# Head 3's below-zero mask straight from the comparison, and one conjunction for all four heads

## Chip, cores and metric

One core of a Trainium2 chip. The metric is device time in microseconds of one execution of the whole program; the median of several runs counts.

## What is computed

Two graph layers over 8192 nodes with 128 features, each behind a layer norm and a relu, each added to its input. `adj` is a random 8192 x 8192 matrix of zeros and ones (about one in a thousand set). The change lies in the first layer, attention with four heads:

```python
h = jnp.einsum('ni,hid->hnd', x, W)
s_dst = jnp.einsum('hnd,hd->hn', h, a_dst)
s_src = jnp.einsum('hnd,hd->hn', h, a_src)
energy = jax.nn.leaky_relu(s_src[:, :, None] + s_dst[:, None, :], negative_slope=0.2)
energy = jnp.where(adj[None] > 0, energy, NEG_INF)
attention = jax.nn.softmax(energy, axis=-1)
h_prime = jnp.einsum('hij,hjd->hid', attention, h)
```

The second layer is two rounds of `relu(h @ w_self.T + (A @ h) @ w_neigh.T)` with the same matrix A.

## The kernel before, in words

The exponential of a leaky relu of a sum s + t is a product of a row part and a column part on either side of zero: one pair of factors where s + t > 0, another where it isn't. So the kernel needs, for each head and each edge, only whether the sum is above zero. Attention then is a product of 0/1 masks with scaled features `X`, kept as a high and a low f16 part, and the row factors are multiplied in at the end.

**Stages.** `input_stage` normalises, projects, finds the row and column terms and begins to pack the matrix into bits (`PK`). `attention_stage` does the masked sums and packs the rest of the matrix beside them. `graph_stage` does the second layer.

**Order in the attention stage.** Eight groups g of 1024 target rows (8 tiles k of 128); within a group 64 blocks n of 128 source nodes. Group 0 and group 7 are written out, groups 1 to 6 are a hardware loop on each engine. For one block:

- VectorE's `unpack` (L606) turns bits of `PK` into edge bytes `AU`: 0x40 (2.0 in fp8) for an edge, else 0. Eight instructions give four blocks.
- `compare` writes one 128 x 1024 fp8 mask per head into `MK`, 2.0 where s + t > 0, else 0. ScalarE does heads 0 to 1 or 0 to 2 (L565, 2.6 on average), VectorE the rest (L618). `MK` has four slots (`SLOTS`), and each has five masks: the four heads and, in place 4 (`HEADS`), head 3's mask below zero. A comparison waits (`masks_free`) until TensorE is through with the block four before.
- VectorE's `mask` then cuts the masks to the edges, two fp8 bytes at a time as 16-bit words: head 3 AND edges (L629), heads 0 to 2 AND edges by one operation with the edges broadcast (L631, waits for ScalarE by `gt_act`), and head 3's below mask as head 3's mask XOR edges (L633), which tells TensorE (`masks_ready`).
- TensorE (`heads_of`, `edges_of`, all recorded at L502) runs ten matmuls for each of the eight tiles: two on the edges, six on heads 0 to 2, two on head 3, above and below. `masks_free` follows. In between it runs the packing matmuls (L137) for strips that POOL loads.

VectorE's order around it, by `step`: mask(n), compare(n+1), then in two of every four blocks four `unpack`s; in groups 1 to 7 twelve `epilogue` operations (L686 to L712) of the group before are put behind blocks 3 to 30. At a group's end `start(g+1)` compares and masks block 0 and compares block 1, then `copy_acc` (L646 to L649) frees TensorE's banks (`ev_dve`). SP loads the next group's row terms `SN` when the last comparisons are done (`load_s_after`), each load broadcasting to 128 partitions.

Where two waits stand ahead of one operation, the code puts a `sem_inc(waited, 1)` in between, which carries them; the epilogue does that in front of each of its operations.

Of the kernel before, what the change touches and what calls it, by code (L numbers as in the profile page):

```python
# [29 lines left out]
ALU = mybir.AluOpType  # L30
# [10 lines left out]
P = 128  # L41
N = 8192
D = 128
NB = N // P
HEADS = 4
# [17 lines left out]
GW = PLANES * P  # L63
XH = HEADS - 1
# [361 lines left out]
def attention_stage(nc, mem, packing, x, srow_dram, x1_dram):  # L426
# [3 lines left out]
    with ExitStack() as ctx:  # L430
        sb = lambda n, s, d: ctx.enter_context(nc.sbuf_tensor(n, s, d))
        sem = lambda n: ctx.enter_context(nc.semaphore(n))
# [8 lines left out]
        waited = sem("waited")  # L441
        s_in = [sem(f"s_in{h}") for h in range(HEADS)]
        unpacked = sem("unpacked")
        gt_act, gt_dve = sem("gt_act"), sem("gt_dve")
        above_ready = sem("above_ready")
        masks_ready = sem("masks_ready")
        masks_free = sem("masks_free")
        acc_done = sem("acc_done")
# [153 lines left out]
        def _(dve):  # L602
# [19 lines left out]
            def mask(g, n):  # L622

                if n % CHUNK == 0:
                    dve.wait_ge(unpacked, g * (2 * NB) + (2 * n + PLANES))
                m = MK[:, n % SLOTS].bitcast(U16)
                edges = AU[:, n // CHUNK % 2, n % CHUNK].rearrange("p r w -> p (r w)")
                dve.wait_ge(gt_dve, g * NB + (n + 1))
                dve.tensor_tensor(m[:, XH], m[:, XH], edges, ALU.bitwise_and).then_inc(above_ready, 1)  # L629
                dve.wait_ge(gt_act, g * NB + (n + 1))  # L630
                dve.tensor_tensor(m[:, 0:XH], m[:, 0:XH], edges.unsqueeze(1).broadcast_to([P, XH, GW // 2]), ALU.bitwise_and)  # L631
                dve.wait_ge(above_ready, g * NB + (n + 1))
                dve.tensor_tensor(m[:, HEADS], m[:, XH], edges, ALU.bitwise_xor).then_inc(masks_ready, 1)  # L633

            def start(g):

                compare(g, 0)
                for n in range(EARLY):
                    mask(g, n)
                    compare(g, n + 1)  # L640
# [11 lines left out]
            def step(g, n, last=False):  # L652

                if n >= EARLY:
                    mask(g, n)
                    if n < NB - 1:
                        compare(g, n + 1)
                if n % CHUNK >= 2:
                    q = n // CHUNK + 1
                    to, q = (g, q) if q < NB // CHUNK else (g + 1, 0)  # L660
                    if q == 0 and last:
                        return
                    if q > 0:
                        for b in range(4):
                            unpack(to, q, 4 * (n % CHUNK - 2) + b)
                    elif n == NB - 1:
                        dve.wait_ge(packing.pk_ready, to * 8 + 9)
                        for b in range(PLANES):
                            unpack(to, 0, b)
# [456 lines left out]
def build(nc, x, adj, W, a, ws0, wn0, ws1, wn1, ident, packw, out):  # L1126
    srow_dram = nc.dram_tensor("srow", (HEADS, N), F32, kind="Internal").ap()
    x1_dram = nc.dram_tensor("x1", (N, D), F32, kind="Internal").ap()
    with ExitStack() as ctx:
        mem = {"PK": ctx.enter_context(nc.sbuf_tensor("PK", [P, OCT, NB, QW], U16))}  # L1130
        with ExitStack() as inner:
            for name, shape, dt in (("X", [P, NB, 2, HEADS, 2 * HC], F16), ("TB", [P, NB, HEADS], F32),
                                    ("NT", [P, NB, HEADS], F32), ("AB", [P, NB, 2 * HEADS], F32),
                                    ("MEAN", [P, D], F32), ("HMAX", [P, 1], F32)):
                mem[name] = inner.enter_context(nc.sbuf_tensor(name, shape, dt))
            packing = Packing(nc, inner, adj, packw, mem["PK"])
            input_stage(nc, mem, packing, x, W, a, ident, srow_dram)
            attention_stage(nc, mem, packing, x, srow_dram, x1_dram)
        graph_stage(nc, mem, ident, ws0, wn0, ws1, wn1, x1_dram, out)
# [27 lines left out]
```

## Time and profile before

| | us |
|---|---|
| median of 3 runs | 2858.78 |
| lowest, highest | 2848.18, 2860.65 |
| the profiled execution | 2864.6 |
| its span | 2862.8 |
| VectorE busy | 2206.0 |
| TensorE matmuls busy | 2599.8 |
| ScalarE busy | 1564.1 |
| mean granted TensorE clock | 0.97 |

Busy time is the time in which an engine has at least one instruction running; start times are microseconds from the span's start. PE is TensorE, DVE VectorE, ACT ScalarE. "x<-y" names what is written and read. In brackets behind an instruction of the timeline stands how long its engine was idle before it, and what ended that; "issue" means that nothing in the profile shows what it waited for.

### The profile page before, as it was taken

To read this page: it belongs to the slowest core of one execution; us is meant where nothing else is said; L and a number is where in the kernel's file an instruction comes from. 1 tells how busy PE (TensorE), PEld (TensorE's weight loads), DVE (VectorE), ACT (ScalarE), POOL (GpSimd) and SP (SyncE) were. 2 spreads that over 40 slices of the span, in tenths; PEclk is the share of its full clock that TensorE was granted. 3 is DMA by queue.
4 is the path that set the end of the run, shared out by engine and by line. 5 is a ranking of instruction groups with operands and counts; after the bars stand their busy time and mean duration, and the time that the engine had idled before them with its cause. 6 is when DMAs were issued, how large, how long until landed. Compare 5 with 4: busy or idle time off the path is not lost. (4 is left out here: it accounts for less than half of the span.)

```text
span 2862.8 us, 116735 instructions
## 1 busy us (share of the span) xinstructions
PE 2599.8 (91%) x49801; PEld 2060.8 (72%) x49801; DVE 2206.0 (77%) x8059; ACT 1564.1 (55%) x1622; POOL 153.6 (5%) x266
## 2 busy tenths in 40 slices
PE   4589999899988988989989989969999999999999
PEld 4589999899988988989988989834444444444444
DVE  5789899899889889989989989977555556555554
ACT  3489888878878878978978989822000000000000
POOL 1100100000000100101100000000000000000000
PEclk9799999999999989999999999989999999999999
DMA  7765545545535535545545410020000000000000
GB/s 110 87 75 45 73 43 57 72 44 55 73 37 58 69 42 58 50 64 59 49 65 59 37 33 18 4 86 1 1 1 0 0 0 1 25 5 30 0 29 15
DMA packets 59505, 116.66 MB, mean 41 GB/s; under 512 B 6816, under 2 KB 16032, under 8 KB 59040
## 3 DMA queue, kind: packets, MB, share of 16 engines
q0 software_dynamic: 36864, 67.13, 27.1%
q1 hardware_dynamic: 22176, 42.54, 4.3%
q8 instruction: 388, 6.36, 0.9%
q14 instruction: 77, 0.63, 0.1%
HBM read 302.45 MB, written 8.52 MB: 109 GB/s over the span
## 5 line engine op out<-in xcount | busy, mean ns | idle before, releaser
L565 ACT ACTIVATE MK<-SN,TB 128x1024 fp8e5<-128x1024 f32 x1328 | 1415.3, 1138 | 259.2 <-PE acc L502 213.6
L502 PE MATMUL acc<-X,MK 128*128 128x66 f16 x32768 | 1416.9, 195 | 80.9 <-issue 69.3
L502 PEld LDWEIGHTS acc<-X,MK 128*128 128x128 fp8e5 x32768 | 1343.6, 98 | 94.9 <-issue 94.0
L502 PE MATMUL acc<-X,AU 128*128 128x99 f16 x8192 | 1018.2, 213 | 46.3 <-DVE MK L633 13.1
L842 PE MATMUL sum<-ED,HS 128*128 128x512 fp8e5 x4096 | 891.5, 380 | 1.0 <-issue 0.5
L985 DVE TENSOR_SCALAR ED<-PK 128x128 uint16 (+1 forms) x4096 | 463.3, 189 | 373.0 <-PE sum L842 372.9
L842 PEld LDWEIGHTS sum<-ED,HS 128*128 128x128 f16 x4096 | 400.7, 98 | 480.8 <-issue 6.3
L618 DVE TENSOR_SCALAR MK<-SN,NT 128x1024 fp8e5<-128x1024 f32 x720 | 521.2, 748 | 88.0 <-DMA SN<-srow 55.1
L502 PEld LDWEIGHTS acc<-X,AU 128*128 128x128 fp8e5 x8192 | 528.5, 99 | 44.5 <-issue 43.7
L631 DVE TENSOR_TENSOR MK<-MK,AU 128x1536 uint16<-128x1536 uint16 x512 | 487.9, 953 | 75.7 <-ACT MK L565 74.6
L122 POOL DMA_DIRECT2D CA<-in_adj x256 | 152.5, 597 | 1473.7 <-PE PKP L137 1443.8
L629 DVE TENSOR_TENSOR MK<-MK,AU 128x512 uint16<-128x512 uint16 x512 | 216.4, 423 | 17.8 <-issue 5.7
L137 PE MATMUL PKP<-PW,CA 128*128 128x8 bf16 x4096 | 181.9, 174 | 52.9 <-issue 40.5
L964 ACT ACTIVATE NH<-sum,SC 128x512 f32<-128x512 f32 x16 | 10.6, 685 | 376.5 <-PE sum L842 366.1
L633 DVE TENSOR_TENSOR MK<-MK,AU 128x512 uint16<-128x512 uint16 x512 | 214.4, 419 | 0.0
L964 ACT ACTIVATE NH<-sum 128x512 f32<-128x512 f32 x16 | 9.1, 596 | 362.2 <-PE sum L842 351.0
L137 PEld LDWEIGHTS PKP<-PW,CA 128*128 128x128 fp8e5 x4096 | 163.9, 117 | 55.9 <-issue 55.2
L606 DVE TENSOR_SCALAR AU<-PK 128x256 uint16 (+1 forms) x1016 | 159.0, 222 | 0.0
L970 ACT CAST HS<-bank 128x512 f16<-128x512 f32 x16 | 9.4, 585 | 96.2 <-PE bank L885 96.2
L144 ACT CAST PK<-PKP 128x512 f32 (+1 forms) x64 | 36.1, 564 | 37.3 <-PE PKP L137 37.3
L853 PE MATMUL bank<-NH,WTT 128*128 128x512 f32 x64 | 32.7, 592 | 0.0
L940 ACT ACTIVATE HB<-ZB 128x512 f32<-128x512 f32 x16 | 10.1, 629 | 35.8 <-DVE ZB L1022 35.8
(115 smaller groups left out, 640.5 us busy)
## 6 DMA issues: line engine op xcount, KB each, us to landing
CA<-in_adj POOLq DMA_DIRECT2D x256, 256.0 KB, 5.2
SN<-srow SPq DMA_DIRECT2D x32, 512.0 KB, 5.5
PK<-in_x SPq DMA_DIRECT2D x8, 512.0 KB, 10.7
XG<-in_x SPq DMA_DIRECT2D x8, 512.0 KB, 4.1
x<-XG SPq DMA_DIRECT2D x8, 512.0 KB, 5.1
H1T<-x SPq DMA_DIRECT2D x8, 512.0 KB, 6.4
XL<-x SPq DMA_DIRECT2D x16, 256.0 KB, 3.1
out<-XL SPq DMA_DIRECT2D x16, 256.0 KB, 3.0
```

The costliest lines, as they stand in the source:

```text
L122: pool.dma_start(self.CA[:, c, :], self.strips[T, c]).then_inc(self.strip_in[c], 16)
L137: mm = pe.matmul(self.PKP[:, o * PLANES + b, :], columns[:, b, :], self.PW[:], start=True, stop=True)
L144: act.copy(self.PK[:, ds(u, 1), :, ds(word, 8)].squeeze(1), self.PKP[:]).then_inc(self.pk_ready, 1)
L502: return pe.matmul(acc[:, bank, col:col + width], lhs, rhs, start=first, stop=last, skip_group_check=True)
L565: c = act.activation(MK[:, n % SLOTS, h, :], SN[:, h, :], ACT.Relu, bias=TB[:, n, h:h + 1], scale=BIG, saturate=False)
L606: dve.tensor_scalar(AU[:, q % 2, :, b, :], PK[:, ds(g, 1), CHUNK * q:CHUNK * q + CHUNK, :].squeeze(1), abs(6 - b), 0x4040, ALU.logical_shi ...
L618: c = dve.tensor_scalar(MK[:, n % SLOTS, h, :], SN[:, h, :], NT[:, n, h:h + 1], 2.0, ALU.is_gt, ALU.mult, saturate=False)
L629: dve.tensor_tensor(m[:, XH], m[:, XH], edges, ALU.bitwise_and).then_inc(above_ready, 1)
L631: dve.tensor_tensor(m[:, 0:XH], m[:, 0:XH], edges.unsqueeze(1).broadcast_to([P, XH, GW // 2]), ALU.bitwise_and)
L633: dve.tensor_tensor(m[:, HEADS], m[:, XH], edges, ALU.bitwise_xor).then_inc(masks_ready, 1)
L842: mm = pe.matmul(acc[m][:], HS[:, n, part, :], edges, start=(n == 0 and part == 0), stop=(n == NB - 1 and part == 1))
L985: op = dve.tensor_scalar(ED[:, slot, :, b, :], PK[:, 2 * p:2 * p + 2, ds(n, 1), :].squeeze(2), abs(6 - b), 0x4040, ALU.logical_shift_left ...
```

## The change

Two operations in place of three. Head 3's mask below zero is made first, from the comparison's raw mask: XOR with the constant 0x4040 turns it over, AND with the edges cuts it (one `scalar_tensor_tensor`). Then one AND with the broadcast edges cuts all four heads in place. It waits for the first operation, which reads what it overwrites, and for ScalarE, with a `sem_inc(waited, 1)` in between. `above_ready` is renamed `below_ready`.

```diff
@@ mask(g, n)
                 dve.wait_ge(gt_dve, g * NB + (n + 1))
-                dve.tensor_tensor(m[:, XH], m[:, XH], edges, ALU.bitwise_and).then_inc(above_ready, 1)
+                dve.scalar_tensor_tensor(m[:, HEADS], m[:, XH], 0x4040, edges, ALU.bitwise_xor, ALU.bitwise_and) \
+                   .then_inc(below_ready, 1)
                 dve.wait_ge(gt_act, g * NB + (n + 1))
-                dve.tensor_tensor(m[:, 0:XH], m[:, 0:XH], edges.unsqueeze(1).broadcast_to([P, XH, GW // 2]), ALU.bitwise_and)
-                dve.wait_ge(above_ready, g * NB + (n + 1))
-                dve.tensor_tensor(m[:, HEADS], m[:, XH], edges, ALU.bitwise_xor).then_inc(masks_ready, 1)
+                dve.wait_ge(below_ready, g * NB + (n + 1))
+                dve.sem_inc(waited, 1)
+                dve.tensor_tensor(m[:, 0:HEADS], m[:, 0:HEADS], edges.unsqueeze(1).broadcast_to([P, HEADS, GW // 2]),
+                                  ALU.bitwise_and).then_inc(masks_ready, 1)
```

## Rows read from the trace of the kernel before

**Rows 1.** The page: VectorE's busy share in tenths, in 40 slices of the span

```profile
DVE  5789899899889889989989989977555556555554
```

**Rows 2.** Stretches: length; PE, PEld, DVE, ACT, POOL busy us (count); granted clock, DMA share, GB/s

```profile
153.90:346.80 192.90, 184.58 (x5384) 183.66 (x5385) 178.81 (x400) 171.38 (x166) 18.90 (x32) 0.99 0.55 52
367.80:557.60 189.80, 181.32 (x5252) 179.86 (x5248) 178.82 (x393) 169.33 (x164) 17.76 (x28) 0.99 0.49 50
582.40:774.50 192.10, 181.29 (x5217) 180.00 (x5214) 179.24 (x393) 169.53 (x164) 16.48 (x28) 0.98 0.50 50
804.40:998.10 193.70, 179.92 (x5211) 178.39 (x5208) 179.26 (x393) 170.10 (x164) 16.81 (x28) 0.99 0.49 50
1026.50:1220.00 193.50, 179.56 (x5212) 178.22 (x5209) 179.03 (x393) 170.07 (x164) 16.56 (x28) 0.99 0.51 51
1245.80:1435.20 189.40, 179.80 (x5253) 178.22 (x5249) 178.69 (x393) 169.41 (x164) 18.30 (x28) 1.00 0.52 52
1459.50:1651.10 191.60, 180.50 (x5250) 179.35 (x5247) 178.98 (x393) 169.90 (x164) 13.98 (x24) 0.99 0.44 45
1671.60:1852.30 180.70, 169.74 (x4900) 167.46 (x4897) 177.64 (x392) 165.05 (x156) 0.00 (x0) 1.00 0.03 10
```

**Rows 3.** The same view, group 4 cut into an early and a late part

```profile
1041.80:1089.00 47.20, 45.55 (x1342) 45.40 (x1339) 46.99 (x102) 43.64 (x43) 4.23 (x8) 1.00 0.48 43
1089.00:1220.00 131.00, 120.63 (x3519) 119.64 (x3519) 119.49 (x265) 112.37 (x109) 12.34 (x20) 1.00 0.55 56
```

**Rows 4.** Waits from 154 to 1853 us: us in total, times, longest

```profile
ACT MK L565 <- PE acc L502: 213.6, 188, 12.6
...
DVE MK L631 <- ACT MK L565: 74.6, 95, 2.0
```

**Rows 5.** VectorE's instructions by line and form: count, busy us, mean ns

```profile
L631 DVE TENSOR_TENSOR MK<-MK,AU 128x1536 uint16<-128x1536 uint16 x512 | 487.9, 953 | 75.7 <-ACT MK L565 74.6
...
L629 DVE TENSOR_TENSOR MK<-MK,AU 128x512 uint16<-128x512 uint16 x512 | 216.4, 423 | 17.8 <-issue 5.7
...
L418 DVE SCALAR_TENSOR_TENSOR X<-X,PK 128x2112 f16<-128x2112 f16 x8 | 18.7, 2354 | 0.0
...
L1015 DVE SCALAR_TENSOR_TENSOR NM<-MV,RS 128x8 f32<-128x8 f32 x8 | 1.3, 167 | 0.3
```

**Rows 6.** Timeline of VectorE, one block of group 4: start us, length us

```profile
1045.24 0.75 DVE L618 TENSOR_SCALAR MK<-SN,NT 128x1024 fp8e5<-128x1024 f32 x1
1046.02 0.42 DVE L629 TENSOR_TENSOR MK<-MK,AU 128x512 uint16<-128x512 uint16 x1
1046.36 0.95 DVE L631 TENSOR_TENSOR MK<-MK,AU 128x1536 uint16<-128x1536 uint16 x1
1047.23 0.42 DVE L633 TENSOR_TENSOR MK<-MK,AU 128x512 uint16<-128x512 uint16 x1
1047.56 0.75 DVE L618 TENSOR_SCALAR MK<-SN,NT 128x1024 fp8e5<-128x1024 f32 x1
```

**Rows 7.** Timeline of VectorE, the last group's epilogue, each operation waiting for the one before

```profile
1858.80 2.36 DVE L692 TENSOR_TENSOR EV<-EV,AB 128x2112 f32<-128x2112 f32 x1
1861.31 1.26 DVE L694 TENSOR_TENSOR EV<-EV 128x1056 f32<-128x1056 f32 x1
```

**Rows 8.** Timeline of TensorE between groups 3 and 4

```profile
1009.86 0.59 PE L502 MATMUL acc<-X,MK 128*128 128x66 f16 x8
1014.49 0.33 PE L137 MATMUL PKP<-PW,CA 128*128 128x8 bf16 x6 [4.04 <-issue]
1017.26 2.12 PE L137 MATMUL PKP<-PW,CA 128*128 128x8 bf16 x58 [2.43 <-issue]
```

**Rows 9.** Timelines of VectorE and TensorE between groups 0 and 1

```profile
353.65 0.75 DVE L618 TENSOR_SCALAR MK<-SN,NT 128x1024 fp8e5<-128x1024 f32 x1 [5.78 <-DMA SN<-srow]
...
359.69 5.49 PE L502 MATMUL acc<-X,AU 128*128 128x99 f16 x64 [2.88 <-DVE EV L649]
```

**Rows 10.** The view of rows 2, a stretch of the input stage

```profile
78.40:102.30 23.90, 17.15 (x251) 16.61 (x248) 13.05 (x29) 5.96 (x14) 5.80 (x11) 1.00 0.92 88
```

More of the change, by code:

```diff
@@ L444, in attention_stage @@
         gt_act, gt_dve = sem("gt_act"), sem("gt_dve")
-        above_ready = sem("above_ready")
+        below_ready = sem("below_ready")
         masks_ready = sem("masks_ready")
```

## The prediction, made before the change was run

> **What bounds the kernel now.** I read the page first, then stretches, then single instructions. The page [rows 1] shows VectorE at eight or nine tenths up to about 1860 us and at five to seven after that: the change touches the attention stage alone, eight groups of 64 mask blocks between 154 and 1853 us, and the 1000 us behind it keep their price.
>
> I then cut that stage into the eight stretches in which a group's masks flow, from the moment TensorE gives back the group's first mask slot to the last mask written (group 0: from its first mask) [rows 2]. The reader is to see a constant: VectorE is busy 177.6 to 179.3 us in each, while the stretches last 180.7 to 193.7 us. VectorE idles 9 to 14 us in groups 0 to 6 and 3.1 us in group 7; TensorE is busy 170 to 185 us. The two are close to balance. Inside a group it changes hands [rows 3]: early, where the epilogue of the group before is spread over the blocks, VectorE is busy 46.99 of 47.2 us and sets the pace; later it idles 11.5 of 131 us. The waits say what for: 74.6 us in 95 pieces ahead of L631, on ScalarE's comparisons, and ScalarE itself stood 213.6 us for slots that TensorE had not freed [rows 4]. So in the later part TensorE sets the pace, with VectorE a little short of it. An addition to VectorE's work first eats this idle time, then lengthens every group.
>
> **The change part by part.** *Removed:* per block L629 (423 ns), L631 (953 ns) and L633, 512 of each [rows 5]. Durations overlap, so what counts is from start to start [rows 6]: L629 at 1046.02, L631 at 1046.36, L633 at 1047.23, next comparison at 1047.56. That is 0.34 + 0.87 + 0.33 = **1.54 us** a block. The follower starts some 0.08 us before its predecessor's record ends (423 - 340, 953 - 870 ns), as none of them waits for the one right in front.
>
> *Added, the conjunction over four heads.* L629 and L631 give (953 - 423)/1024 = 0.518 ns an element at 16 bits with two inputs; 2048 elements cost 953 + 512 x 0.518 = 1218 ns, start to start 1218 - 83 = **1.135 us**. It is the same form as L631 with one more head, so there is no second end.
>
> *Added, the scalar_tensor_tensor.* No row has one with 16-bit operands alone. Ends: the rate of L629, 423 ns; or the rate of the two scalar_tensor_tensor rows, L418 with 2112 elements in 2354 ns and L1015 with 8 in 167 ns, thus (2354 - 167)/2104 = 1.04 ns an element and 167 + 504 x 1.04 = 691 ns [rows 5]. L418 mixes 16- and 32-bit operands, which may be what slows it. I take **0.69 us**, since it is the row of the same operation, and keep 0.42 for the range.
>
> *Added, a wait.* The conjunction overwrites head 3's slot, which the operation in front of it reads, so it waits for that one's end with a semaphore instruction of its own in between. The epilogue has this very form: L692 starts at 1858.80 and takes 2.36, L694 starts at 1861.31, so 0.15 us from end to start [rows 7]. The low end is L629 behind its comparison, 1045.24 + 0.75 to 1046.02, 0.03 us [rows 6], a wait carried by the instruction itself. I take **0.15**, since here as in the epilogue an instruction stands between. Behind the waiting conjunction on VectorE are the next comparison, the unpacking and the epilogue; TensorE waits for it through masks_ready and ScalarE through the slots.
>
> In sentences by themselves: the Trainium skill (VectorE: DVE Perf Modes, section "The DRAIN you can't avoid") holds that an operation waits until VectorE's pipe is empty, that a semaphore in between costs nothing extra, and (section "Rules for kernel authors") that operations rather than semaphores are to be saved. It speaks for this change, three operations becoming two. The starts at 0.34 us behind a 423 ns operation [rows 6] and at 0.15 us after an end [rows 7] don't agree: here a waited step costs 0.08 + 0.15 = 0.23 us more than an unwaited one.
>
> The sum per block is 0.69 + 0.15 + 1.135 = 1.975 us against 1.54: **+0.435 us**. The values for the next waits can be worked out during the 1.2 us conjunction, so I cost them at nothing. No DMA and nothing on SP, POOL, ScalarE or TensorE is moved. The strips that POOL loads follow TensorE, as before. ScalarE's comparisons (ScalarE is busy 165 to 171 us a stretch [rows 2]) are no longer what VectorE waits for, except at a group's head.
>
> *Per group.* After the change VectorE sets the pace throughout. Group 7, which it sets already, idles 3.1 us: I leave this in each. A stretch of 60 blocks (n = 4 to 63; 63 blocks in group 0) becomes busy + 3 + 60 x 0.435 = busy + 29. Group by group, from [rows 2]: group 0 192.9 to 209.2, then 189.8, 192.1, 193.7, 193.5, 189.4, 191.6 to about 208 each, and 180.7 to 206.8. The gains are 16.3 + 18.1 + 16.2 + 14.7 + 14.7 + 18.4 + 16.5 + 26.1 = **+141 us**.
>
> *Between the groups.* The gaps between these stretches are 21.0, 24.8, 29.9, 28.4, 25.8, 24.3 and 20.5 us, 174.7 in all [rows 2]. The long ones come from TensorE finishing late: before group 4 it still ran old masks at 1009.86, then stood 4.04 and 2.43 us with no wait shown and ran 6 + 58 matmuls of packing ahead of the edges [rows 8]. The short one before group 1 is set by SP's load and VectorE: landing, first comparison at 353.65, and TensorE released by L649's copy at 359.69 [rows 9]. With VectorE as the slower one TensorE ends its last block about 3 us behind the last mask, so that its restart (4.0 + 0.3 + 2.4 + 2.1 us) is over when L649 is. I take 21 us for each: **-28 us**; the ends are -28 and 0. Mask 0 of each group costs 0.435 more, but the load leaves 0.435 earlier against the last mask, so nothing is left.
>
> Sum: 141 - 28 = +113, with roundings +110 to +115. The profiled execution took 2864.6 us (span 2862.8), 0.2% over the median of 2858.78. From the median: 2858.8 + 112 = **2970 us**.
>
> **The rivals.**
> *The wait is free, the slow rate holds.* A block then costs 0.61 + 1.135 = 1.745, +0.20 us. Bodies become busy + 15, which is +0 to 5 us by the constant, but the roughly 18 blocks of a group that VectorE already paces can't hide theirs, so at least 3.6 us in groups 0 to 6 and 12 in group 7: some +36, **2895 us**. For it: [rows 6], where 0.03 us is enough behind a comparison. Against it: [rows 7]. In a sentence by itself: this is the case that the first of the two pages would have.
> *The new operation runs at L629's rate, the wait holds.* 0.42 + 0.15 + 1.135 = 1.705, +0.165 us: 3 us in seven groups and 10 in the last, some +31, **2890 us**. For it: L629 is the same data. Against it: L418. In a sentence by itself: the Trainium skill (Vector Engine (DVE) Microarchitecture Reference, section 5.1) names copy, cast, tensor_scalar and tensor_tensor as those with faster modes switched on, which speaks for the slow rate; no row here has this operation at 16 bits.
> *Both, and it ends faster.* 0.34 + 1.135 = 1.475, -0.065 us a block, on the 60 blocks of group 7 and some 18 in each of the others: 186 x 0.065 = -12, **2847 us**. It decides if the conjunction starts under 0.40 us after the operation in front; the dependence makes it wait at least the 0.42 us of L629's duration, so this needs both unknowns past their near rows.
> *TensorE falls to 1.2 GHz while it waits for masks.* It has 180 us of work in a stretch of 208. Its clock is granted at 1.00 (2.4 GHz) in a stretch of the input stage where it is busy 17.15 of 23.90 us, 72% [rows 10]; here it would be 87%. A fall costs nothing until its work is stretched by 28 us, a mean grant of about 0.87 in the stretch. At a mean of 0.80 it needs 225 us, 17 more than VectorE: +136, **3105 us**. Epilogue operations up to 2.36 us long [rows 7] open the largest holes.
>
> **How the numbers follow.** Forecast 0.78; free wait 0.09; fast rate 0.07; both 0.02; clock 0.04. The forecast's own bounds: 0.03 for the wait takes 0.12 x 480 = 57 us away, no saving between groups adds 28, thus 2913 to 3000. Reaching to the free wait and allowing some us of scatter above gives 2895 to 3005, which leaves out the fast rate, the faster case and the clock. About 0.5% (14 us) is what a measurement can tell from no change. The forecast, the free wait, the clock and nearly all of the fast rate are slower by more: 0.93; within 0.5%, 0.05, holds the faster case's smaller half and whatever of the fast rate VectorE's idle time swallows; faster 0.02.
>
> **What would show it.** Right: a scalar_tensor_tensor row near 690 ns and a conjunction row near 1218 ns, 512 each; about 75 us of VectorE idle ahead of the conjunction, released by VectorE itself; the wait on ScalarE's comparisons mostly gone; VectorE's busy time up by about 512 x (1.825 - 1.54) = 146 us; stretches near 208 us and gaps near 21; TensorE's waits for the conjunction many times today's; the graph stage as long as now. Wrong: a 423 ns row, an idle time of 0.03 us, stretches that stay at 190 to 194, or grants well under 0.9 inside the stretches.

## The result, and the profile after

The median went from 2859.72 us (2848.18 to 2871.24, 4 runs) to **2956.19 us** (2955.17 to 2964.54, 4 runs): a ratio of **1.034** (95% interval 1.030 to 1.039), slower by 96.5 us. The profiled execution has a span of 2953.4 us against 2862.8, so 90.6 us more.

The two new operations in the view by line and form (count, busy us, mean ns, idle us ahead of them), which answer to [rows 5]:

```profile
L634 DVE TENSOR_TENSOR MK<-MK,AU 128x2048 uint16<-128x2048 uint16 x512 | 627.2, 1225 | 81.8 <-ACT MK L565 13.1 <-DVE MK L629 2.5
...
L629 DVE SCALAR_TENSOR_TENSOR MK<-MK,AU 128x512 uint16<-128x512 uint16 x512 | 352.4, 688 | 12.2
```

One block in VectorE's timeline (start us, length us), to be laid beside [rows 6]:

```profile
1093.74 0.68 DVE L629 SCALAR_TENSOR_TENSOR MK<-MK,AU 128x512 uint16<-128x512 uint16 x1
1094.56 1.22 DVE L634 TENSOR_TENSOR MK<-MK,AU 128x2048 uint16<-128x2048 uint16 x1
1095.70 0.75 DVE L618 TENSOR_SCALAR MK<-SN,NT 128x1024 fp8e5<-128x1024 f32 x1
```

The reader is to see the hole: L629 ends at 1094.42, L634 starts at 1094.56. From L629's start to the next comparison it takes 0.82 + 1.14 = 1.96 us, where three operations took 1.54.

The eight stretches, cut at the same two marks as [rows 2] (length; busy us and count of PE, PEld, DVE, ACT, POOL; granted clock, DMA share, GB/s):

```profile
154.50:360.80 206.30, 191.53 (x5488) 189.03 (x5488) 194.77 (x336) 173.31 (x167) 18.67 (x32) 0.99 0.53 53
379.60:584.60 205.00, 186.28 (x5348) 184.03 (x5344) 194.71 (x334) 170.64 (x166) 15.60 (x28) 0.99 0.48 51
605.00:811.00 206.00, 187.56 (x5343) 185.38 (x5340) 194.69 (x333) 171.94 (x166) 16.07 (x28) 0.98 0.49 52
830.60:1036.80 206.20, 187.85 (x5347) 184.95 (x5344) 194.66 (x333) 172.51 (x166) 16.51 (x28) 0.99 0.49 53
1057.20:1262.70 205.50, 186.86 (x5357) 184.38 (x5353) 194.81 (x333) 171.83 (x166) 16.31 (x28) 0.99 0.49 52
1283.10:1490.30 207.20, 187.86 (x5339) 185.54 (x5336) 194.85 (x333) 172.72 (x166) 16.89 (x28) 0.98 0.48 52
1511.90:1719.00 207.10, 188.02 (x5338) 185.56 (x5335) 194.77 (x333) 172.59 (x166) 14.32 (x24) 0.98 0.42 46
1738.00:1942.70 204.70, 173.77 (x4877) 169.78 (x4873) 194.74 (x333) 165.33 (x156) 0.00 (x0) 0.99 0.03 8
```

All eight are now alike, 204.7 to 207.2 us, group 7 too, which packs nothing. Their sum is 1648.0 us against 1523.7, **+124.3 us**. The gaps between them are 18.8, 20.4, 19.6, 20.4, 20.4, 21.6 and 19.0 us, 140.2 against 174.7 in all, **-34.5 us**. The two together make 89.8 of the 90.6 us. Behind the stage nothing moved: 1010.7 us from the last mask to the end against 1010.5.

The waits of that stage (us in total, times, longest), beside [rows 4]:

```profile
ACT MK L565 <- PE acc L502: 289.7, 228, 9.3
...
PE acc L502 <- DVE MK L634: 131.0, 178, 10.5
...
DVE MK L634 <- ACT MK L565: 13.1, 13, 1.9
```

VectorE hardly waits for ScalarE any more (13.1 us against 74.6), and TensorE waits 131.0 us in 178 pieces for the conjunction, where in the kernel before it waited 24.0 us in 23 for the last mask operation, L633:

```profile
PE acc L502 <- DVE MK L633: 24.0, 23, 10.1
```

### The profile page after: what moved, and what is told of

Same layout as the page of the kernel before. It is cut to its first block and busy times, and to the rows that moved or that the text cites. A ratio compares the mean times of both kernels' runs of the same rounds, so it can differ in the third digit from the quotient of the medians.

```text
span 2953.4 us, 116735 instructions
## 1 busy us (share of the span) xinstructions
PE 2627.1 (89%) x49801; PEld 2078.8 (70%) x49801; DVE 2339.9 (79%) x7547; ACT 1567.2 (53%) x1622; POOL 149.0 (5%) x266
## 5 line engine op out<-in xcount | busy, mean ns | idle before, releaser
L634 DVE TENSOR_TENSOR MK<-MK,AU 128x2048 uint16<-128x2048 uint16 x512 | 627.2, 1225 | 81.8 <-ACT MK L565 13.1
L629 DVE SCALAR_TENSOR_TENSOR MK<-MK,AU 128x512 uint16<-128x512 uint16 x512 | 352.4, 688 | 12.2
L1071 DVE TENSOR_SCALAR OT<-bank 128x512 f32<-128x512 f32 x16 | 11.1, 692 | 23.6 <-PE bank L855 23.6
L942 ACT ACTIVATE HB<-ZB 128x512 f32<-128x512 f32 x16 | 10.1, 629 | 35.8 <-DVE ZB L1024 35.8
```

The source lines that it names most:

```text
L629: dve.scalar_tensor_tensor(m[:, HEADS], m[:, XH], 0x4040, edges, ALU.bitwise_xor, ALU.bitwise_and) \
L634: dve.tensor_tensor(m[:, 0:HEADS], m[:, 0:HEADS], edges.unsqueeze(1).broadcast_to([P, HEADS, GW // 2]), ALU.bitwise_and).then_inc(masks_re ...
```

## The experiments

Each ratio is to the kernel before, run in the same job on the same chip. "Block" is the time from the first mask operation's start to the next comparison's, as read in the timeline (where the XOR stands behind the comparison, its own 0.34 us from start to start is added to the conjunction's 1.13); "group 7" is the length of the last stretch, where no packing blurs what VectorE does.

| kernel | block us | group 7 us | ratio (95%) |
|---|---|---|---|
| before | 1.54 | 180.7 | 1 |
| both costs gone | 1.47 | 176.6 | 0.997 (0.995 to 0.999) |
| XOR behind the comparison | 1.47 | 176.0 | 1.004 (1.001 to 1.006) |
| fast rate, wait kept | 1.70 | 189.5 | 1.010 (1.007 to 1.013) |
| slow rate, no wait | 1.74 | 191.5 | 1.010 (1.007 to 1.014) |
| new operation alone | 1.81 | 195.9 | 1.017 (1.014 to 1.021) |
| wait carried by the conjunction | 1.86 | 198.1 | 1.021 (1.018 to 1.025) |
| the change | 1.96 | 204.7 | 1.034 (1.030 to 1.039) |

The two costs add up in the block: from 1.47 us with both gone, the slow rate adds 0.27 (1.74) and the wait 0.23 (1.70), together 1.97 where the change has 1.96. They add up in group 7 too, where VectorE alone counts: 176.6 + 14.9 + 12.9 = 204.4 us of 204.7. In the whole time they do not: each one removed by itself takes away 2.4 of the 3.4%, so the ratios are no shares of the loss. It is the later part of a group that makes the difference: from block 32's first mask operation to block 63's it takes 100.6 us in groups 1 to 6 of the change, 92.4 to 95.4 without the slow rate, and without both costs 93.5 to 103.1, so no less. TensorE sets the pace in that part, as the runs with its work cut show further down.

**A plain operation in place of the scalar_tensor_tensor.**

```diff
-                dve.scalar_tensor_tensor(m[:, HEADS], m[:, XH], 0x4040, edges, ALU.bitwise_xor, ALU.bitwise_and) \
-                   .then_inc(below_ready, 1)
+                dve.tensor_tensor(m[:, HEADS], m[:, XH], edges, ALU.bitwise_xor).then_inc(below_ready, 1)
```

> The changed kernel with one edit: the first operation of the pair is a plain 16-bit tensor_tensor (XOR of the comparison with the edges) in place of the scalar_tensor_tensor. Left out: the AND behind that XOR, so the below mask is not cut to the edges. The wait, its semaphore instruction and the conjunction over four heads stay. Theory (the scalar_tensor_tensor runs at one element a cycle, 0.69 us, where a tensor_tensor takes 0.42): operation 0.42 + gap 0.14 + conjunction 1.14 = 1.70 us a block against 1.96, stretches of about 190 us against 206, some 2870 to 2885 us in all. Rival (the loss is the wait alone, the rate is hidden by it): the pair keeps 1.9 us, over 2930 us.

Measured 2878.68 us. The same operands, the same wait, 0.42 us in place of 0.69:

```profile
1097.08 0.42 DVE L629 TENSOR_TENSOR MK<-MK,AU 128x512 uint16<-128x512 uint16 x1
1097.63 1.23 DVE L633 TENSOR_TENSOR MK<-MK,AU 128x2048 uint16<-128x2048 uint16 x1
1098.78 0.75 DVE L618 TENSOR_SCALAR MK<-SN,NT 128x1024 fp8e5<-128x1024 f32 x1
```

So the rate is a cost of its own: without it 2.4 of the 3.4% are gone. The rival, which had the rate hidden by the wait, falls.

**The wait on the conjunction itself.**

```diff
                 dve.wait_ge(gt_act, g * NB + (n + 1))
-                dve.wait_ge(below_ready, g * NB + (n + 1))
                 dve.sem_inc(waited, 1)
+                dve.wait_ge(below_ready, g * NB + (n + 1))
```

> The changed kernel with the two waits ahead of the conjunction exchanged: the semaphore instruction carries the wait for ScalarE's comparison, the conjunction itself the wait for the operation in front. Theory (of the 0.14 us between the two, 0.11 is the semaphore instruction, 0.03 the wait): gap 0.03 to 0.04, 1.85 us a block, stretches of 199 to 200 us, about 2905 us. Rival (the gap is the emptying of VectorE's pipe, whatever carries the wait): gap 0.14, 2956 us as the changed kernel.

Measured 2913.4 us:

```profile
1095.31 0.69 DVE L629 SCALAR_TENSOR_TENSOR MK<-MK,AU 128x512 uint16<-128x512 uint16 x1
1096.03 1.23 DVE L634 TENSOR_TENSOR MK<-MK,AU 128x2048 uint16<-128x2048 uint16 x1
1097.17 0.75 DVE L618 TENSOR_SCALAR MK<-SN,NT 128x1024 fp8e5<-128x1024 f32 x1
```

The hole shrinks to 0.03 us (1096.00 to 1096.03), group 7 by 6.6 us. Of the 0.14 us, 0.11 is the semaphore instruction that stands between, and the rival, a gap of 0.14 whatever carries the wait, falls. 2913 us lies 8 over what was expected.

**No dependence between the two.**

```diff
-        MK = sb("MK", [P, SLOTS, HEADS + 1, GW], F8)
+        MK = sb("MK", [P, SLOTS, HEADS + 2, GW], F8)
...
-                    c = dve.tensor_scalar(MK[:, n % SLOTS, h, :], SN[:, h, :], NT[:, n, h:h + 1], 2.0,
+                    c = dve.tensor_scalar(MK[:, n % SLOTS, h + 1, :], SN[:, h, :], NT[:, n, h - 2:h - 1], 2.0,
...
-                dve.scalar_tensor_tensor(m[:, HEADS], m[:, XH], 0x4040, edges, ALU.bitwise_xor, ALU.bitwise_and) \
+                dve.scalar_tensor_tensor(m[:, HEADS + 1], m[:, HEADS], 0x4040, edges, ALU.bitwise_xor, ALU.bitwise_and) \
...
-                dve.wait_ge(below_ready, g * NB + (n + 1))
-                dve.sem_inc(waited, 1)
-                dve.tensor_tensor(m[:, 0:HEADS], m[:, 0:HEADS], edges.unsqueeze(1).broadcast_to([P, HEADS, GW // 2]),
+                dve.tensor_tensor(m[:, 0:HEADS], m[:, 1:HEADS + 1], edges.unsqueeze(1).broadcast_to([P, HEADS, GW // 2]),
```

> The changed kernel without the dependence between its two operations: each slot has a sixth place, comparisons write places 1 to 4, the conjunction reads 1 to 4 and writes 0 to 3, the scalar_tensor_tensor reads 4 and writes 5; so the wait and the semaphore instruction go, and TensorE waits for both operations. VectorE's comparison thresholds are kept for two heads only, to make room. Theory (a waited step costs 0.08 + 0.14 us more than an unwaited one): operation to conjunction 0.61 us start to start, 1.75 us a block, stretches of about 193 us, 2870 to 2890 us. Rival (the semaphore costs nothing extra, only the scalar_tensor_tensor's rate does): 1.96 us a block and 2956 us as before this edit.

Measured 2880.68 us:

```profile
1095.57 0.69 DVE L631 SCALAR_TENSOR_TENSOR MK<-MK,AU 128x512 uint16<-128x512 uint16 x1
1096.17 1.22 DVE L634 TENSOR_TENSOR MK<-MK,AU 128x2048 uint16<-128x2048 uint16 x1
1097.31 1.41 DVE L620 TENSOR_SCALAR MK<-SN,NT 128x1024 fp8e5<-128x1024 f32 x2
```

L634 starts 0.60 us behind L631, 0.09 ahead of that record's end. So the dependent form costs 0.82 - 0.60 = 0.22 us a block: 0.11 for the semaphore instruction, and as much for waiting until the first operation has ended. The rival, in which the semaphore costs nothing and the block stays at 1.96 us, falls.

**The new operation alone.** The below mask from the comparison, but two conjunctions as before, head 3's last.

```diff
+                dve.tensor_tensor(m[:, 0:XH], m[:, 0:XH], edges.unsqueeze(1).broadcast_to([P, XH, GW // 2]), ALU.bitwise_and)
                 dve.wait_ge(below_ready, g * NB + (n + 1))
-                dve.sem_inc(waited, 1)
-                dve.tensor_tensor(m[:, 0:HEADS], m[:, 0:HEADS], edges.unsqueeze(1).broadcast_to([P, HEADS, GW // 2]),
-                                  ALU.bitwise_and).then_inc(masks_ready, 1)
+                dve.tensor_tensor(m[:, XH], m[:, XH], edges, ALU.bitwise_and).then_inc(masks_ready, 1)
```

> One part of the change alone: the scalar_tensor_tensor makes the below mask from the comparison, but the conjunctions stay two, heads 0 to 2 first and head 3 last, so nothing waits for the operation right in front. Theory: start to start 0.61 + 0.87 + 0.34 = 1.82 us a block, no idle time between the three, stretches of about 197 us, about 2885 to 2895 us. Rival (the operation over four heads or the wait is what costs): 1.55 us a block and 2860 us as the kernel before.

Measured 2899.64 us, slightly over the range. Block 1.81 us:

```profile
1096.34 0.69 DVE L629 SCALAR_TENSOR_TENSOR MK<-MK,AU 128x512 uint16<-128x512 uint16 x1
1096.94 0.95 DVE L632 TENSOR_TENSOR MK<-MK,AU 128x1536 uint16<-128x1536 uint16 x1
1097.81 0.42 DVE L634 TENSOR_TENSOR MK<-MK,AU 128x512 uint16<-128x512 uint16 x1
1098.15 0.75 DVE L618 TENSOR_SCALAR MK<-SN,NT 128x1024 fp8e5<-128x1024 f32 x1
```

Three operations with the slow one, 1.017, are quicker than two with the slow one and the wait, 1.034. The rival's 1.55 us a block falls: the new operation costs by itself.

**Who sets the pace: TensorE's work cut, before and after.** Left out: the low part of heads 0 to 2, three of ten matmuls a tile.

```diff
                     add_to(slots[h], n, mask, X[:, n, 0, h, :], False, False)
-                    add_to(slots[h], n, mask, X[:, n, 1, h, :], False, last)
```

(the remaining one takes over `last`)

> The kernel before with three of TensorE's ten matmuls a tile left out: the low part of heads 0 to 2 (528 columns in place of 726). Theory (VectorE paces the early part of a group and TensorE the later one): with TensorE out of the way stretches fall from 189 to 194 us to what VectorE needs, 180 to 183 us, all groups alike, about 2760 to 2800 us. Rival (VectorE alone sets the pace already): stretches and time stay.

> The changed kernel with the same matmuls left out. Theory (VectorE sets the pace throughout): stretches stay at 205 to 207 us, and only TensorE's restart between groups is shorter, 2930 to 2956 us in all. Rival (TensorE's lower clock or its matmuls carry part of the loss): stretches fall by over 5 us, under 2915 us.

Measured 2741.27 us (ratio 0.961, 0.957 to 0.965) for the kernel before. Its stretches of groups 1, 4 and 7, columns as above:

```profile
350.60:531.30 180.70, 148.95 (x3867) 145.63 (x3863) 177.69 (x393) 168.43 (x165) 21.53 (x28) 0.96 0.53 56
...
949.90:1130.50 180.60, 145.39 (x3866) 141.91 (x3862) 177.58 (x393) 169.57 (x166) 23.58 (x28) 0.99 0.54 58
...
1548.50:1729.00 180.50, 136.35 (x3414) 131.05 (x3410) 177.71 (x393) 163.29 (x156) 0.00 (x0) 0.96 0.03 9
```

And 2944.39 us (ratio 1.032, 1.028 to 1.037) for the changed one, the same groups:

```profile
380.90:585.60 204.70, 151.61 (x3797) 147.46 (x3793) 195.32 (x334) 169.94 (x164) 16.64 (x28) 0.94 0.47 50
...
1053.80:1259.50 205.70, 149.26 (x3869) 145.24 (x3865) 195.18 (x333) 171.90 (x166) 16.72 (x28) 0.98 0.48 52
...
1728.40:1932.90 204.50, 131.98 (x3359) 126.17 (x3355) 194.74 (x333) 164.33 (x155) 0.00 (x0) 0.98 0.03 8
```

With TensorE's work cut VectorE needs about 180.6 us a group before and 205 after, in each of groups 1 to 7. The stretches of the changed kernel hardly move (1642.7 us in all against 1648.0): VectorE sets them throughout, and a mean grant as low as 0.94 (that is, part of the stretch at 1.2 GHz) costs nothing there with the lighter work. In the kernel before, the stretches of groups 1 to 6, 189.4 to 193.7 us, fall to 180.7: TensorE carried 9 to 13 us of each, and this is what hid part of VectorE's new work.

Where in a group TensorE carried it is seen from the starts of the first mask operation of blocks 8, 32 and 63 of group 4, first in the kernel before, then in the one with TensorE's work cut (L628 there, as a line is gone):

```profile
1043.69 0.42 DVE L629 TENSOR_TENSOR MK<-MK,AU 128x512 uint16<-128x512 uint16 x1
...
1119.07 0.43 DVE L629 TENSOR_TENSOR MK<-MK,AU 128x512 uint16<-128x512 uint16 x1
...
1218.40 0.43 DVE L629 TENSOR_TENSOR MK<-MK,AU 128x512 uint16<-128x512 uint16 x1
```

```profile
966.04 0.42 DVE L628 TENSOR_TENSOR MK<-MK,AU 128x512 uint16<-128x512 uint16 x1
...
1041.42 0.42 DVE L628 TENSOR_TENSOR MK<-MK,AU 128x512 uint16<-128x512 uint16 x1
...
1128.92 0.42 DVE L628 TENSOR_TENSOR MK<-MK,AU 128x512 uint16<-128x512 uint16 x1
```

Blocks 8 to 32 take 75.4 us in both, and it is 75.4 or 75.5 in every one of groups 1 to 7: VectorE alone paces this part. Blocks 32 to 63 take 99.3 us before (95.4 to 99.3 in groups 1 to 6) and 87.5 with the cut: here TensorE set the pace. In groups 1 to 6 of the changed kernel the same two parts take 85.5 and 100.6 us. So the early part pays the new work in full (10.1 us, 24 x 0.42), and the late part only 1 to 5 us of its 31 x 0.42 = 13.

The gaps between the groups of the kernel before, so cut, are 17.0, 19.2, 19.0, 19.1, 19.4, 19.0 and 18.2 us: the long gaps were TensorE's lateness. The expectation's lower end for this run, 2760 us, left out how much the gaps give.

**Both costs gone.** Six places as above and the plain XOR; left out: the AND of the below mask.

```diff
-                dve.scalar_tensor_tensor(m[:, HEADS + 1], m[:, HEADS], 0x4040, edges, ALU.bitwise_xor, ALU.bitwise_and) \
-                   .then_inc(below_ready, 1)
+                dve.tensor_tensor(m[:, HEADS + 1], m[:, HEADS], edges, ALU.bitwise_xor).then_inc(below_ready, 1)
```

> Both costs gone: six places as in the run without the dependence, and a plain 16-bit tensor_tensor in place of the scalar_tensor_tensor (the AND of the below mask left out). Theory: 0.34 + 1.13 = 1.47 us a block, 0.07 under the kernel before, worth it only where VectorE sets the pace: group 7's stretch 177 us in place of 181, 2838 to 2855 us against 2853 to 2860. Rival (two operations in place of three save a fixed cost each): 1.40 us a block or less, under 2830 us.

Measured 2844.1 us against 2850.0 of the kernel before, with 1.47 us a block, not the rival's 1.40. So this is what one operation fewer brings here: 0.07 us a block, 0.3% of the time.

**The XOR behind the next comparison.** One conjunction over four heads first; `below(g, n)` holds the XOR and is called after `compare(g, n + 1)`.

```diff
                     mask(g, n)
                     compare(g, n + 1)
+                    below(g, n)
```

> The kernel before with one conjunction over four heads first, then the next block's comparison, then the XOR of head 3, which by then waits for nothing. Theory: 1.14 + 0.34 = 1.47 us a block, minus 0.07, but TensorE hears of each block one comparison later, 2835 to 2855 us against 2853 to 2860. Rival (the later signal starves TensorE): slower than the kernel before.

Measured 2860.51 us against 2850.0, slower by 0.4%; the expected gain did not come, and the time is the rival's. Group 7 fell to 176.0 us as worked out, but the gaps between the groups grew to 22.0, 29.4, 29.0, 29.1, 27.0, 28.4 and 19.6 us, 184.5 in all against 174.7, and in the other groups VectorE's time went into waiting for ScalarE:

```profile
DVE MK L631 <- ACT MK L565: 115.2, 132, 2.4
```

which was 74.6 us [rows 4]. That the later signal is what lengthens the gaps is argued, not shown.

**The epilogue spread over the group**, kernel before otherwise unchanged.

```diff
-EP_AT = {3: 0, 6: 1, 9: 2, 12: 3, 14: 4, 15: 5, 16: 6, 17: 7, 19: 8, 22: 9, 26: 10, 30: 11}
+EP_AT = {5: 0, 10: 1, 15: 2, 20: 3, 24: 4, 26: 5, 28: 6, 30: 7, 35: 8, 41: 9, 47: 10, 53: 11}
```

> The kernel before with the twelve epilogue operations behind blocks 5 to 53 in place of 3 to 30; nothing else changes. Theory (in the kernel before VectorE sets the pace early in a group, where the epilogue stands, and idles 11.5 us later): the early loss of some 18 blocks is moved to where VectorE has idle time, 3 to 5 us less in each of groups 1 to 7, 2815 to 2840 us against 2850. Rival (TensorE's own rate sets the stretch wherever the epilogue stands): within 0.3% of the kernel before.

Measured 2851.18 us against 2862.45, ratio 0.998 (0.995 to 1.000): 11 us where 21 (3 in each of seven groups) was the least expected, at the edge of what can be told, and within the 0.3% that the rival gave. The stretches of groups 2 to 6 fell to 188.9, 190.3, 188.7, 187.9 and 187.6 us in the one profile, by 1.5 to 4.8 each, but not towards 181. That TensorE is next once VectorE's early hump is gone fits this, but is not shown: no run has this order together with TensorE's work cut.

**Both of these together.**

> The same epilogue order together with the conjunction over four heads and the XOR behind the next comparison. Theory: VectorE's saving of 0.07 us a block only counts in group 7, where the XOR-behind run gave 4.7 us, and the longer gaps between groups of that run (184.5 against 174.9 us) stay: 2815 to 2845 us, no faster than the spread order alone beyond 0.3%. Rival (with the epilogue out of the way the saving counts in all groups): 15 us or more under the spread order alone.

Measured 2861.47 us against 2862.45, ratio 1.000 (0.998 to 1.002), outside the expected 2815 to 2845 us, though the second half of the expectation came true: it is no faster than the spread order alone. Group 7 took 175.8 us, the gaps 178.5 us in all, and the stretches of groups 1 to 6 190.3 to 193.0 us, no shorter than in the spread order. The saving counts nowhere but in group 7. Apart from the run with TensorE's work cut, no version here beats the kernel before by more than 0.3%.

## Why the prediction was right, and where its terms were off

*What bounds it.* Shown. VectorE paced the early part and group 7, TensorE the rest; after the change VectorE paces everything. The two runs with TensorE's work cut say so without any inference from waits, down to the part of a group: 75.4 us for blocks 8 to 32 with and without the cut.

*The conjunction.* 1218 ns forecast, 1225 measured, start to start 1.135 and 1.14.

*The scalar_tensor_tensor.* 0.69 us forecast, 688 ns measured: 16-bit operands alone make it no quicker than mixed ones. The row of the same operation was the right one to take, not the row with the same data. The Trainium skill (Vector Engine (DVE) Microarchitecture Reference, section 5.1) names copy, cast, tensor_scalar and tensor_tensor as those with the faster modes switched on; the 688 ns against 423 for a tensor_tensor on the same operands agree.

*The wait.* 0.15 forecast, 0.14 measured, and the low end of 0.03 is what it costs when the conjunction carries the wait itself. The idle time ahead of L634 is 81.8 us in all, 13.1 of it for ScalarE; the view puts only 2.5 to L629, so that the rest, about 512 x 0.14, belongs to the wait and its semaphore instruction is shown by the runs that change them, not by this view. From start to start the dependent pair takes 0.82 us and the independent one 0.60, 0.22 us a block, so the rival in which the wait is free falls. The Trainium skill (VectorE: DVE Perf Modes, section "The DRAIN you can't avoid") says of a chain of copies that a semaphore behind each costs nothing extra. These 0.22 us don't agree, and the measurement decides.

*The sum per block.* 0.435 forecast, 1.96 - 1.54 = 0.42 measured.

*The stretches.* This is a term that was mis-sized: +141 forecast, +124.3 measured, 17 us less. Most of it is VectorE's busy time. For 483 blocks the forecast had 0.285 us each (0.69 + 1.135 - 1.54), 138 us; the sums of the stretches give 1558.0 - 1430.5 = 127.5, 10 us less. In group 7 it rose by 194.7 - 177.6 = 17.1 us, just 60 x 0.285; in groups 0 to 6 by 15.4 to 16.2. The base was too high there: with TensorE's work cut VectorE is busy 177.6 to 177.7 us in each of groups 1 to 7, where the kernel before had 178.7 to 179.3 in groups 1 to 6. An operation that stood waiting no longer overlaps the end of the one in front; from the 95 waits of [rows 4], two of them in group 7, and the 0.08 us of overlap in [rows 6] I estimate 93 x 0.08 = 7 us, which were counted as work and went when VectorE stopped waiting. The holes make another 5 us (0.14 in place of 0.15). The 3 us of other idle time a group were about right: 1648.0 - 1558.0 - 483 x 0.14 = 22 us is left against 8 x 3 = 24.

*Between the groups.* -28 forecast, -34.5 measured: the mechanism holds, and the saving was larger than forecast, as all gaps but one (21.6) fell below the shortest of before (20.5). TensorE's restart is as priced, here behind group 4 (start, length, idle ahead):

```profile
1269.81 0.34 PE L137 MATMUL PKP<-PW,CA 128*128 128x8 bf16 x6 [4.07 <-issue]
1272.88 2.13 PE L137 MATMUL PKP<-PW,CA 128*128 128x8 bf16 x58 [2.73 <-issue]
1274.87 5.50 PE L502 MATMUL acc<-X,AU 128*128 128x99 f16 x64
```

VectorE's last copy there:

```profile
1271.95 0.49 DVE L651 COPY EV<-acc 128x330 f32<-128x330 f32 x1
```

TensorE ended the old group at 1269.81 - 4.07 = 1265.74, 3 us behind the last mask (1262.7). Ahead of group 4 of the kernel before it was 1014.49 - 4.04 = 1010.45 [rows 8], 12 us behind the last mask at 998.1 [rows 2]. One step differs from the forecast: the restart was to be over when the copy is, but the copy ended at 1272.44 and the matmuls on the edges began 2.4 us later, behind the packing. The copy came early because the next group's row terms did. VectorE's wait for that load, before and after (us in total, times, longest):

```profile
DVE MK L618 <- DMA SN<-srow: 42.2, 7, 6.6
```

```profile
DVE MK L618 <- DMA SN<-srow: 19.4, 7, 3.5
```

That is 3 us less for each gap, where the forecast had mask 0 and an earlier load cancel out. Why the load landed so much earlier stays open. It fits that the first and the last gap, of which the forecast expected no saving, shrank too, from 21.0 and 20.5 to 18.8 and 19.0 us.

*The total.* Both misses lie on the same side: 17 us less in the stretches and 7 less between the groups, so +89.8 us in the profiles against the +113 of the forecast's sum. In the medians it is 2956 in place of 2970. That the miss looks smaller there is luck: the profiled execution of before lay 5 us over its median, the profiled one of the change 1 us under its own. VectorE's busy time rose by 2339.9 - 2206.0 = 133.9 us, 146 forecast, for the reason given under the stretches; TensorE's wait for the conjunction went from 24.0 to 131.0 us.

*The other rivals.* The fast rate is out by L629's 688 ns, and the clock as its condition didn't arise: the grants in the changed kernel's stretches are 0.98 to 0.99. The fast rate and the free wait were also run as kernels: the plain operation (which leaves out an AND) and the pair without the dependence lost 26 and 28 us to the kernel before, where 31 and 36 had been worked out, and the change lost 96. The faster case, again without the AND, gained 6 us of its 12.

## What to carry to other kernels

Count an edit by what each operation does to the engine's start-to-start time, not by the number of operations: two operations took 1.96 us where three took 1.54, as the fused one lost the 16-bit rate (0.69 against 0.42 us) and the order made the second wait for the first. If an operation must wait for the one in front on the same engine, let it carry that wait itself and put other waits on the separate semaphore instruction (0.03 against 0.14 us here), or put unrelated work between. And where two engines are close to balance, price a slower engine against its busy time in a stretch, not against the stretch: 25 us more of VectorE's time a group (60 x 0.42) cost 12 to 18 us in the stretches of groups 0 to 6 and 24 in group 7, and over a quarter of that (34.5 of 124.3 us) came back between the groups, where TensorE was no longer late.

## What was not expected

Every stretch of the kernel before with TensorE's work cut took 180.5 to 180.7 us in groups 1 to 7, with VectorE busy 177.6 to 177.7: VectorE's work per group is constant to about 0.1 us. So the 180.7 us of group 7 in the kernel before [rows 2] had shown VectorE's floor for all groups, and could have been used as the base of the sum in place of busy time plus 3: with the measured 0.42 it gives 180.7 + 25.2 = 205.9 us, and the stretches of groups 1 to 7 took 204.7 to 207.2.
